# Neighbourhood attention in 8x8 query tiles of two heads, with a block-diagonal stationary operand and moved side work

### What does this kernel compute?

```python
qkv = depthwise3x3(einsum("nchw,oc->nohw", ln_c(x), w_qkv)) + b_dw
q, k = rotary(q, theta), rotary(k, theta)            # 8 heads of 64
# each query sees a 7x7 window of keys, shifted inward at the borders
attn = softmax(einsum("nahwe,nahwkle->nahwkl", q, kg) * 64 ** -0.5)
out = einsum("nahwp,nahwpe->nahwe", attn, vg)
x = x + einsum("nchw,oc->nohw", out, w_out) + b_out
t = to_tokens(x); y = ln_t(t)
p = softmax(y @ router_w.T + bias); top 6 of 64 experts, capacity 768 tokens
t = t + shared_experts(y) / 2 + sum over chosen of gate * expert(y)
```

### What does the change do?

A unit is now two heads of one tile of 8x8 queries, as two products. The stationary operand of the scores holds the 64 queries of one head in the upper rows and left columns, those of another in the lower rows and right columns, and zeros elsewhere; its 128 score rows are 64 queries of either head against 14x14 = 196 keys. The values of two heads are multiplied together, and the two diagonal blocks of the result are copied out. ScalarE, no longer GpSimd, forms the query tiles. The inverse sums are spread by one product of 512 columns. On GpSimd the scatters now follow the root and precede the bias addition and the widening. Expert numbers and slots are written straight into their lists. The value windows are 8 of 14 columns in place of 4 of 22. Score banks go from four to three, and the banks of transposes and of values each become two that alternate. The diff, cut:

```diff
-K_ID, K_BEFORE, K_UPTO, K_IOTA, K_P, K_GROUP, K_END = 0, 128, 256, 320, 576, 577, 578
-
-
-Q_ROWS, Q_COLS = 8, 16
-K_ROWS, K_COLS = Q_ROWS + KW - 1, Q_COLS + KW - 1
+K_ID, K_BEFORE, K_UPTO, K_IOTA, K_P, K_GROUP, K_SAME, K_PLACE, K_END = 0, 128, 256, 320, 576, 577, 578, 706, 770
+
+
+Q_ROWS, Q_COLS, SIDE = 8, 16, 8
+K_ROWS, K_COLS = SIDE + KW - 1, SIDE + KW - 1
 KEYS = K_ROWS * K_COLS
-K_CHUNKS, K_PART = 3, 5 * K_COLS
+K_CHUNKS, K_PART = 2, KEYS // 2
 STRIPS, TILES_A_STRIP = IMG // Q_ROWS, IMG // Q_COLS
-FIRST_COL = [min(max(t * Q_COLS - KW // 2, 0), IMG - K_COLS) for t in range(TILES_A_STRIP)]
+WINDOWS = IMG // SIDE
+FIRST_COL = [min(max(t * SIDE - KW // 2, 0), IMG - K_COLS) for t in range(WINDOWS)]
...
-    row, col = i // Q_COLS, i % Q_COLS
+    k[:, K_SAME:K_SAME + P] = i[:, None] // HD == i[None, :] // HD
+    k[:, K_PLACE:K_PLACE + HD] = i[:, None] % HD == i[None, :HD]
+    row, col = i % HD // SIDE, i % SIDE
...
-                        for w in range(TILES_A_STRIP):
+                        for w in range(WINDOWS):
...
-        q_tile = [sb(f"q_tile{s}", [P, CC, TILES_A_STRIP, P]) for s in range(2)]
+        q_tile = [sb(f"q_tile{s}", [P, CC, WINDOWS, P]) for s in range(2)]
...
-        ps_s = [ps(f"ps_s{b}") for b in range(4)]
-        ps_t = ctx.enter_context(nc.psum_tensor("ps_t", [P, 2, CH], fp32))
-        ps_o, ps_x = ps("ps_o"), ps("ps_x")
+        ps_s = [ps(f"ps_s{b}") for b in range(3)]
+        ps_t = [ps(f"ps_t{b}") for b in range(2)]
+        ps_o = [ps(f"ps_o{b}") for b in range(2)]
+        ps_x = ps("ps_x")
...
-                def load_values(T):
-                    wait(sp, value_done, CC * (T - 2))
-                    s, t = divmod(T, TILES_A_STRIP)
-                    for c in range(K_CHUNKS):
-                        n = min(K_PART, KEYS - c * K_PART)
-                        at = first_row(s) * K_COLS + c * K_PART
-                        sp.dma_start(v[T % 3][0:n, c, :], v_win[t, at:at + n, :]).then_inc(v_in[T % 3], 16)
+                def load_values(n):
+
+                    wait(sp, value_done, 2 * (n - 3))
+                    s, t = divmod(n, WINDOWS)
+                    at = first_row(s) * K_COLS
+                    sp.dma_start(v[n % 4][0:K_PART, :, :], v_win[t, at:at + KEYS, :].rearrange("(c p) n -> p c n", p=K_PART)).then_inc(v_in[n % 4], 16)
 
...
                 def score_heads(u):
-                    T, h = divmod(u, CC)
+                    T, w = divmod(u, CC)
                     s, t = divmod(T, TILES_A_STRIP)
-                    if h == 0 and t == 0:
+                    t = 2 * t + w // 2
+                    if w == 0 and t == 0:
                         pe.wait_ge(strip_in[s % 2], 16 * (s // 2 + 1))
-                        pe.wait_ge(q_tiled, CC * (s + 1))
-                    wait(pe, masked, 2 * (u - 1))
+                        pe.wait_ge(q_tiled, NH * (s + 1))
                     for a in range(2):
-                        at = slice(a * HD, (a + 1) * HD)
-                        nc.tensor.matmul(ps_s[u % 2 * 2 + a][:, 0:KEYS].rearrange("p (r c) -> p r c", c=K_COLS),
-                                         q_tile[s % 2][at, h, t, :],
-                                         k[s % 2][at, h, :, FIRST_COL[t]:FIRST_COL[t] + K_COLS], start=True, stop=True).then_inc(scored, 1)
+                        m, h = 2 * u + a, 2 * (w % 2) + a
+                        wait(pe, masked, m - 2)
+                        nc.tensor.matmul(ps_s[m % 3][:, 0:KEYS].rearrange("p (r c) -> p r c", c=K_COLS), q_tile[s % 2][:, h, t, :],
+                                         k[s % 2][:, h, :, FIRST_COL[t]:FIRST_COL[t] + K_COLS], start=True, stop=True).then_inc(scored, 1)
 
                 def turn_heads(u):
                     pe.wait_ge(exp_done, 2 * u + 2)
-                    wait(pe, turn_copied, u)
+                    wait(pe, turn_copied, u - 1)
                     for a in range(2):
                         for c in range(K_CHUNKS):
-                            last = nc.tensor.transpose(ps_t[0:K_PART, a, c * P:(c + 1) * P],
-                                                       prob[(2 * u + a) % 8][:, c * K_PART:(c + 1) * K_PART], ident)
+                            at = (K_CHUNKS * a + c) * P
+                            last = nc.tensor.transpose(ps_t[u % 2][0:K_PART, at:at + P], prob[(2 * u + a) % 8][:, c * K_PART:(c + 1) * K_PART], ident)
                     last.then_inc(turned, 1)
 
                 def value_heads(u):
-                    T, h = divmod(u, CC)
+                    n, w = divmod(u, 2)
                     pe.wait_ge(turn_copied, u + 1)
-                    if h == 0:
-                        pe.wait_ge(v_in[T % 3], 16 * K_CHUNKS * (T // 3 + 1))
-                        wait(pe, o_copied, T)
-                    for c in range(K_CHUNKS):
-                        for a in range(2):
-                            last = nc.tensor.matmul(ps_o[a * HD:(a + 1) * HD, h * P:(h + 1) * P], v[T % 3][0:K_PART, c, (2 * h + a) * HD:(2 * h + a + 1) * HD],
-                                                    probT[u % 3][0:K_PART, a, c * P:(c + 1) * P], start=c == 0, stop=c == K_CHUNKS - 1)
+                    if w == 0:
+                        pe.wait_ge(v_in[n % 4], 16 * (n // 4 + 1))
+                        wait(pe, o_copied, 2 * (n - 1))
+                    for a in range(2):
+                        h = 2 * w + a
+                        for c in range(K_CHUNKS):
+                            at = (K_CHUNKS * a + c) * P
+                            last = nc.tensor.matmul(ps_o[n % 2][:, h * P:(h + 1) * P], v[n % 4][0:K_PART, c, h * P:(h + 1) * P],
+                                                    probT[u % 3][0:K_PART, at:at + P], start=c == 0, stop=c == K_CHUNKS - 1)
                     last.then_inc(value_done, 1)
...
-                        pe.wait_ge(widened, T + 1)
+                        pe.wait_ge(widened, 2 * (T + 1))
...
-                        for h in range(CC):
-                            last = nc.tensor.transpose(ps_x[:, h * P:(h + 1) * P], inv_wide[T % 2][:, 2 * h:2 * h + 2, :].rearrange("p h d -> p (h d)"), ident)
-                        last.then_inc(spread, 1)
+                        nc.tensor.matmul(ps_x[:, :], k_sb[:, K_SAME:K_SAME + P], inv_wide[T % 2][:, :, :, :].rearrange("p h r c -> p (h r c)"),
+                                         start=True, stop=True).then_inc(spread, 1)
...
+                def tile_queries(s, h):
+
+                    act.wait_ge(q_in[s % 2], 16 * (s // 2 + 1))
+                    wait(act, scored, 2 * 16 * (s - 1))
+                    for a in range(2):
+                        at = slice(a * HD, (a + 1) * HD)
+                        nc.scalar.activation(q_tile[s % 2][at, h, :, a * HD:(a + 1) * HD].rearrange("p t (r c) -> p t r c", c=SIDE),
+                                             q[s % 2][at, h, :, :].rearrange("p r (t c) -> p t r c", c=SIDE), ACT.Copy).then_inc(q_tiled, 1)
+
...
                 def copy_turned(u):
                     act.wait_ge(turned, u + 1)
                     wait(act, value_done, u - 2)
-                    nc.scalar.activation(probT[u % 3][0:K_PART, :, :], ps_t[0:K_PART, :, 0:K_CHUNKS * P], ACT.Copy).then_inc(turn_copied, 1)
+                    nc.scalar.activation(probT[u % 3][0:K_PART, :], ps_t[u % 2][0:K_PART, :], ACT.Copy).then_inc(turn_copied, 1)
 
                 def tail(i):
-                    T = tile_at(i, 5)
-                    if T is not None:
-                        act.wait_ge(value_done, CC * (T + 1))
-                        wait(act, heads_done, T - 1)
-                        nc.scalar.activation(raw_o[T % 2][:, :], ps_o[:, :], ACT.Copy).then_inc(o_copied, 1)
+                    for half in range(2):
+                        T = tile_at(i, 3 + 2 * half)
+                        if T is not None:
+                            n = 2 * T + half
+                            act.wait_ge(value_done, 2 * (n + 1))
+                            wait(act, heads_done, T - 1)
+                            for a in range(2):
+                                at = slice(a * HD, (a + 1) * HD)
+                                nc.scalar.activation(raw_o[T % 2][at, :].rearrange("p (h r i c) -> p h r i c", h=CC, r=SIDE, c=SIDE)[:, :, :, half, :],
+                                                     ps_o[n % 2][at, :].rearrange("p (h a r c) -> p h a r c", a=2, r=SIDE, c=SIDE)[:, :, a, :, :], ACT.Copy).then_inc(o_copied, 1)
...
+                    s, u = divmod(i - 4, 16)
+                    if 0 <= s and s + 1 < STRIPS and u % 3 == 0 and u < 12:
+                        tile_queries(s + 1, u // 3)
...
-                        nc.vector.tensor_tensor_reduce(score[m % 4][:, :], ps_s[u % 2 * 2 + a][:, 0:KEYS], mask[:, kind, :], -SCALE, 3e38, ALU.add, ALU.min,
+                        nc.vector.tensor_tensor_reduce(score[m % 4][:, :], ps_s[m % 3][:, 0:KEYS], mask[:, kind, :], -SCALE, 3e38, ALU.add, ALU.min,
```

(123 more changed lines are left out.)

### What did one profiled run look like?

How to read it: one execution, slowest core, us unless ns; L and a number is a source line. 1 busy time by engine, 2 the same in 40 slices (tenths; PEclk the granted TensorE clock), 3 DMA queues, 4 the chain that set the end, 5 groups by cost and what they waited for, 6 DMA issues and landing times. The chain is left out here.

```text
span 2927.5 us, 37184 instructions
## 1 busy us (share of the span) xinstructions
PE 2499.7 (85%) x8875; PEld 1264.0 (43%) x8876; DVE 1610.3 (55%) x3033; ACT 815.6 (28%) x1838; POOL 1345.5 (46%) x1428
## 2 busy tenths in 40 slices
PE   6588578217899888965999999999999999799998
PEld 3244233104566555632444444444444444344443
DVE  5999989953676677672222222222222222167777
ACT  2333223005544444411222222222222222111111
POOL 3000000000244444376776777666776676345655
PEclk8889789568998999876999999999999999899999
DMA  4033041245333333115565454565456554656666
GB/s 141 18 86 86 0 97 33 61 109 165 129 114 86 105 112 115 61 48 202 182 228 181 149 174 152 196 224 183 140 167 214 189 181 162 233 175 212 212 207 187
DMA packets 178042, 418.50 MB, mean 143 GB/s; under 512 B 36899, under 2 KB 60707, under 8 KB 168228
## 3 DMA queue, kind: packets, MB, share of 16 engines
q1 hardware_dynamic: 92836, 244.75, 26.1%
q0 software_dynamic: 49408, 107.66, 12.5%
q10 hardware_dynamic: 35712, 65.03, 5.9%
HBM read 296.30 MB, written 121.01 MB: 143 GB/s over the span
## 5 line engine op out<-in xcount | busy, mean ns | idle before, releaser
L1003 POOL DMA_INDIRECT xg<-tn_d,quarter x864 | 817.4, 946 | 347.5 <-issue 257.8
L1036 PE MATMUL ps_u<-w,xT 128*128 x1728 | 784.7, 597 | 29.4 <-DVE xT L1142 29.2
L1147 DVE TENSOR_TENSOR h<-sg,ps_u 128x256 f32<-128x256 f32 x216 | 91.0, 421 | 804.8 <-ACT sg L1090 804.8
L1036 PEld LDWEIGHTS ps_u<-w,xT 128*128 128x128 f32 x1728 | 312.6, 191 | 346.7 <-issue 345.7
L231 PE MATMUL ps_q<-xn,wt 128*128 128x512 f32 x768 | 351.0, 619 | 119.3 <-DMA wt<-in_w_qkv 113.0
L342 DVE SCALAR_TENSOR_TENSOR acc<-raw,tp,acc 128x4096 f32<-128x4096 f32 x96 | 430.3, 4485 | 35.6 <-ACT acc L273 32.2
L1054 PE MATMUL ps_y<-w,hT 128*128 x864 | 406.1, 592 | 1.5 <-ACT hT L1085 1.5
L1218 POOL DMA_INDIRECT got<-rows_d,place x192 | 207.4, 1080 | 197.2 <-DVE place L1349 148.4
L850 POOL COPY q_tile<-q 128x512 f32<-128x512 f32 x32 | 18.3, 626 | 596.3 <-DMA q<-q_d 596.3
L231 PEld LDWEIGHTS ps_q<-xn,wt 128*128 128x128 f32 x768 | 153.1, 201 | 310.3 <-issue 188.5
L1142 DVE STREAM_TRANSPOSE xT<-xg 128x512 f32<-128x512 f32 x216 | 239.8, 1110 | 44.1 <-DMA xg<-tn_d,quarter 24.7
(11 more groups left out here) (177 smaller groups left out, 2835.8 us busy)
## 6 DMA issues: line engine op xcount, KB each, us to landing
w<-in_experts SPq DMA_DIRECT2D x64, 1536.0 KB
rows_d<-y ACTq DMA_DIRECT2D x216, 256.0 KB, 3.2
k<-k_d SPq DMA_DIRECT2D x8, 1792.0 KB, 12.1
v<-v_win SPq DMA_DIRECT2D x64, 220.0 KB
xg<-tn_d,quarter POOLq DMA_INDIRECT x864
v_win<-tmp SPq DMA_DIRECT2D x128, 88.0 KB
rows_d<-zero SPq DMA_DIRECT2D x10, 1024.0 KB, 4.3
xr<-in_x_tok SPq DMA_DIRECT2D x32, 256.0 KB, 2.7
```

What stands on the lines that cost most here:

```text
L1003: nc.gpsimd.indirect_dma_start(out=xg[s][:, f, :], out_offset=None, in_=tn_d.rearrange("n (q c) -> (n q) c", q=QS), in_offset=bass.Indirec ...
L1036: last = nc.tensor.matmul(ps_u[s % 2][:, :], xT[s % 2][:, c * P:(c + 1) * P], w[:, bass.ds(slot, 1), c * 2 * F:(c + 1) * 2 * F].rearrange( ...
```

### What were the times without the change?

| | value |
|---|---|
| median of three runs | 2934.53 us |
| the profiled execution: its time, its span | 2929.36 us, 2927.5 us |
| 780 to 1260 us (attention with routing): busy share PE, DVE, ACT, POOL | 90%, 69%, 46%, 46% |
| granted TensorE clock in the four quarters of that stretch | 0.90, 0.89, 0.92, 0.86 |
| 1240 to 1300 us (last tokens drain): POOL busy in each 20 us | 15.04, 13.43, 15.49 us |
| value stores of the first stage, issues of one round (SyncE) | 32 issues in 15.19 us, begun every 40 us (228.44, 268.16) |

### Faster or slower?

Change in run time: -2.6%.

| | before | after |
|---|---|---|
| median of four runs | 2934.64 us (2932.32 to 2944.2) | 2856.47 us (2854.72 to 2858.69) |
| ratio | | 0.974, interval 0.9715 to 0.9766 |
| span of the profiled execution | 2927.5 us | 2852.9 us |

The account below looks back on a forecast made before the run. Nearly full TensorE, pausing 2.0 us per tile for VectorE, was taken to bound attention; 27 us from tiles and 15 from clock, less 0 to 5 for stores and 8 for drain, took 2934.5 to 2905 us, range 2866 to 2940.

Parts of the forecast that it names:

- shorter tiles at full clock: Attention stage: closing most of TensorE's pause, less its added work, nets 1 us on 27 tiles, 27 us.
- drain: End of the attention stage: the bias addition now stands behind the scatters, costing about 8 us.
- VectorE's chain gets shorter: VectorE per tile: two small copies gone, gates clear of the bias addition, eight masks about 0.1 us shorter; some 2 us.
- the standstill was to close by most of its 2.0 us: TensorE before the transposes: VectorE's saving of some 2 us per tile should close most of the 2.0 us pause.
- TensorE gains nearly 1 us of work per tile: Attention tile: units 0.1 to 0.2 us dearer plus 0.3 us for spreading inverse sums add nearly 1 us.
- the value products: TensorE, per two-head unit: twelve 64-column passes become eight of 128 columns, from 0.81 us to about 1.1.
- The transposes before: TensorE, per two-head unit: six transposes at 0.60 us become four at about 0.40.
- Scores: TensorE, per two-head unit: 308 columns become 196, but heads no longer run together in row halves; 0.72 us, kept at 0.75.
- The spread of the inverse sums: TensorE, per tile: one 512-column product adds 0.3 us.
- about 15 us more: TensorE in the attention stage: steadier work may keep more of its clock, 0.89 before, gaining about 15 us.
- the value stores: First stage: twice as many stores, issues going from 15 to 31 us in a 40 us round, cost 0 to 5 us.

Follow-up runs that it names:

- the new tile alone: Kernel after with the two list copies and GpSimd's old order (root, widening, bias addition, scatters) put back: 2874.79 us, ratio 0.9801 to the kernel before.
- the side work alone: Kernel before with lists written without copies and GpSimd's order changed to root, scatters, bias addition, widening: 2887.18 us, ratio 0.9842.

### Why was the prediction right about the direction and wrong about the size?

**Main cause.** TensorE paces the attention stage, and once per tile it stood still for 2 us until VectorE had emptied a shared bank. The standstill cost its own length, and the granted clock fell to 1.2 GHz behind it eleven times in 26 tiles, for 99 us in all. The change shortened it to 1.35 us, took 0.8 us of work from TensorE per tile, and left no fall: the mean tile went from 19.05 to 16.13 us, which is 75.8 us; the gains and losses elsewhere nearly cancel (the profiled executions lie 74.6 us apart). Half of the 75.8, 37 us, is the clock. With useless products filling the standstill of the kernel before, and nothing else changed, the clock held 2.4 GHz and the kernel took 2894.0 us, against 2930.8 beside it. The tile is the larger part of the change: with the new tile alone and the side work left as it was, the kernel took 2874.8 us, 57 less than before; with the side work alone 2887.2, 45 less. The two overlap, for each gave back most of the low clock by itself: 17 us of it were left with the tile, 24 with the side work.

The terms of the forecast against what the traces give, in us gained:

| term | forecast | measured |
|---|---|---|
| shorter tiles at full clock | 27 | 39 |
| clock | 15 | 37 |
| tiles without routing | none | 10.7 |
| first stage, to the first score product | 0 to -5 | -9.4 |
| drain | -8 | -4.5 |
| experts and shared experts | none | 1.9 |

**Right: the standstill would shrink because VectorE's chain gets shorter.** The lists without copies and GpSimd's new order, put alone into the kernel before, took VectorE's way from the reciprocal to the sum from 6.1 to 5.1 us, the standstill to mostly 1.0 us, and the time to 2887.2 us. The order is the larger part: 2894.2 us alone, the copies 2910.2 alone.

**Mis-sized: the standstill was to close by most of its 2.0 us.** In the whole change it closed by 0.65, to 1.35. In the shorter tile the bias addition again ends after the reciprocal, and the widening behind it is now two operations of 0.63 us in place of one: VectorE's first small operation, `fits`, waits for them and takes 1.09 us on average, where `gates` took 1.10 (850 to 1150 us). The collision moved rather than went. Before, `gates` and the bias addition end within 0.02 us of each other (1012.64 + 1.24 and 1012.60 + 1.26). The Trainium skill, page "SBUF — State Buffer", section "Who interferes with whom", says that a VectorE instruction with two inputs in SBUF, as `gates` has, contends with a GpSimd instruction that reads SBUF, for a shared port pair under an exclusive lock. The trace agrees: `gates` starts 0.04 us behind the bias addition and takes 1.24 us, as long as that does.

**Wrong: "TensorE gains nearly 1 us of work per tile".** This is the step that failed. TensorE lost 0.8 us: without the standstill a tile took 15.6 us before and 14.8 after, and 14.8 with the new tile and the old side work as well. The term that failed most was the value products. Eight passes over full-width weights were put at 1.1 us, as their loads (0.97) plus a gap. The loads do take 0.97 us in the kernel after, but the next products start 0.89 us after the first value product. The transposes before had been put at 0.60 us a unit, but the next products started 0.70 after the first of them; with four in place of six it is 0.43. Scores were put at 0.75 and take 0.67. A unit is 1.99 us so, where the forecast's terms add up to 2.25. The spread of the inverse sums did cost 0.33 more. The side work alone would have given the forecast direction; the tile, which the forecast counted as a loss, brought 31 us on top of it (2887.2 to 2856.5).

**Wrong by more than half: the clock, "about 15 us more".** The step counted 27 tiles at 17.6 us, the period of one undisturbed tile. The mean was 19.05, and the difference is what the low clock cost: 26 x 1.43 = 37 us. It was all given back. In every trace the falls within the 26 tiles follow a standstill of 1.6 us or more; after the change only three of 26 are that long, and none was followed by one. The Trainium skill, page "TensorE: Matmul & The Clock Gate", section "HAM oscillation — how this bites in real kernels", describes matmul bursts that are parted by waits and start at half rate every time. The trace agrees in part: eleven of the 26 standstills before were followed by a fall, and none once they were filled.

**Not forecast: the tiles without routing.** In the first five tiles nothing waits for VectorE; the stretch gave 10.7 us. TensorE had waited there for ScalarE to empty the single value bank, five times 1.48 us, and with two banks it no longer does; and a unit went from 2.32 to 2.00 us.

**Right in kind, too small: the value stores.** 0 to 5 us were allowed for twice as many stores; the last tap of the first stage came 13.8 us later, the first score product 9.4. The issues alone fit (28 to 29 us of a 40 us round), but ScalarE refills a buffer only once its stores are out: it waited 54.3 us for that in place of 30.1, so its copies, and VectorE's taps behind them, came later, and VectorE waited 45.7 us for ScalarE in place of 32.2. No run tried this by itself. The drain cost 4.5 us, about half of the 8 forecast.

**Open.** Why the new tile, with a standstill of 1.9 us put back, saw five short falls (3.4 us each) where the old one saw eleven that lasted up to 13.7. Value products in column halves did not lower the clock, but that kernel stood still for 0.9 us only, so it could not show how a recovery goes. The score halves and the share of transposes were not tried.

### What carries over to other kernels?

Price a saving by the mean period of the stage, not by one clean period: the gap between the two (19.05 against 17.62 us here) is a cost with a cause of its own, and the granted clock in short windows shows it. A repeated standstill of TensorE of some 2 us can cost nearly twice its length (here 26 x 1.78 = 46 us, and 37 us by the low clock), so look first at what the engine that ends it does in the microseconds before, small operations beside GpSimd's large ones above all. Useless products in the gap are a cheap test of how much the clock is worth.

### What did the hardware show that was not expected?

- Added work made a kernel faster: seven products per tile, 1.73 us of TensorE time each tile, took the time from 2930.8 to 2894.0 us.
- The low clock outlasts the standstill: after one of some 2 us TensorE, busy almost without a break, stayed at 1.2 GHz for 3.4 to 13.7 us in the old tile, and for 3.4 in the new one.
- Value products split into two column halves cost more in fp32 than full-width ones: sixteen passes of 64 columns took 1.03 us where eight of 128 took 0.89.
- A six-element operation of VectorE (0.12 us alone) took 1.09 us on average and up to 1.86 beside successive GpSimd operations, and in each kernel the small operation that came next took the wait.
